# A decoder layer's cross attention: tiles 2 to 4 given their own order of work on three engines

### Which function is being tuned?

```python
x = _layernorm(x + _L0_attn_ref(x, ...))               # state-space mixer, chunks of tokens
x = _layernorm(x + _L0_xattn_ref(x, ctx_1024, ...))    # cross attention, 77 keys, causal mask
x = _layernorm(x + _L0_ffn_ref(x, ...))                # slot experts
...
def _L0_xattn_ref(x, context, q_w, q_b, k_w, k_b, v_w, v_b, o_w, o_b):
    ...
    att = jnp.einsum('bhtd,bhsd->bhts', q, k) / jnp.sqrt(jnp.float32(D))
    att = jnp.where(causal[None, None, :, :], att, -jnp.inf)
    att = jax.nn.softmax(att, axis=-1)
    y = jnp.einsum('bhts,bhsd->bhtd', att, v)
    y = y.transpose(0, 2, 1, 3).reshape(B, T, C)
    return y @ o_w + o_b
...
def _L0_ffn_ref(x, ...):
    ...
    o = q + _mha(q, x, x, ...)     # 16 slots look at all tokens
    ...
    y = jnp.einsum('besf,efd->besd', u * g, e_W2) + e_b2[None, :, None, :]   # one expert per slot
    o = o + y.reshape(Bx, NS, D)
    out = _mha(x, o, o, ...)       # the tokens look at the slots
    return out
```

### What was edited?

For cross tiles 2, 3 and 4 the order of operations is written out anew on PE, DVE and ACT. On PE the scores of tiles 5 and 6 are computed one tile earlier than the usual place (at the ends of tiles 2 and 3), and output projection, slot scores and queries change places. On DVE tiles 2 and 3 have their own lists; the statistics of the late mixer rows 14 and 15 move from the end of tiles 2 and 3 into tiles 3 and 4. On ACT the exponents and query copies of tiles 2 and 3 change places, and row 15's normalisation comes behind the query copy of tile 4. In the DMA queue of SP the load of tile 2's probabilities is issued ahead of the store of x2's transposed blocks.

```diff
@@ -1317,9 +1317,11 @@
                     store_probs(sp, t + 1)
                 if before(t, 1):
                     store_x2(sp, t - 1, 1 - u)
+                    if known(t, 1):
+                        load_probs(sp, t + 1)
                     if not known(t, LAST):
                         store_x2T(sp, t - 1)
-                if ahead(t, 1):
+                if ahead(t, 1) and not known(t, 1):
                     load_probs(sp, t + 1)
                 if before(t, 1) and not known(t, LAST):
                     load_x2T(sp, t - 1, 1 - u)
@@ -1403,20 +1405,37 @@
                     project_last(pe)
                     weigh_tokens(pe, t - 2, u)
                     return
-                if ahead(t, 2):
+                if known(t, 2):
                     score(pe, t + 2, seq(2))
-                if known(t, *range(SEAM)):
+                    queries(pe, t + 3, 1 - u, half + 1 + u)
+                    weigh_values(pe, t, seq(0))
+                    project_out(pe, t)
+                    slot_scores(pe, t - 2, u, half - 1)
+                    score(pe, t + 3, seq(3))
+                    turn_slots(pe, t - 2)
+                    weigh_tokens(pe, t - 2, u)
+                    return
+                if known(t, 3):
+                    weigh_values(pe, t, seq(0))
+                    queries(pe, t + 3, 1 - u, half + 1 + u)
+                    slot_scores(pe, t - 2, u, half - 1)
+                    project_out(pe, t)
+                    turn_slots(pe, t - 2)
+                    score(pe, t + 3, seq(3))
+                    weigh_tokens(pe, t - 2, u)
+                    return
+                if ahead(t, 2) and not known(t, SEAM):
+                    score(pe, t + 2, seq(2))
+                if known(t, 0, 1):
                     queries(pe, t + 3, 1 - u, half + 1 + u)
                 weigh_values(pe, t, seq(0))
                 if before(t, 2):
                     slot_scores(pe, t - 2, u, half - 1)
-                if ahead(t, 3) and not known(t, *range(SEAM)):
+                if ahead(t, 3) and not known(t, 0, 1):
                     queries(pe, t + 3, 1 - u, half + 1 + u)
-                if before(t, 2) and not known(t, *range(SEAM)):
+                if before(t, 2):
                     turn_slots(pe, t - 2)
                 project_out(pe, t)
-                if known(t, *range(2, SEAM)):
-                    turn_slots(pe, t - 2)
                 if before(t, 2):
                     weigh_tokens(pe, t - 2, u)
             tiles(pe, step)
@@ -1472,23 +1491,23 @@
                     norm_factors(act, t)
                     scale_rows(act, t, u, half)
                     return
-                if t < EARLY:
+                if t < SEAM - 1:
                     take_queries(act, t + 3)
                 take_yT(act, t)
-                if t < EARLY:
+                if t < SEAM:
                     exponents(act, t + 2)
-                if EARLY <= t < SEAM:
+                if t == SEAM - 1:
                     take_queries(act, t + 3)
                 if t >= 2:
                     slot_exponents(act, t - 2, u)
-                if ahead(t, 2) and t >= EARLY:
+                if ahead(t, 2) and t >= SEAM:
                     exponents(act, t + 2)
                 if t >= 2:
                     take_slotsT(act, t - 2)
+                if ahead(t, 3) and t >= SEAM:
+                    take_queries(act, t + 3)
                 if t in LATE_ROWS:
                     first["normalise"](act, LATE_ROWS[t])
-                if ahead(t, 3) and t >= SEAM:
-                    take_queries(act, t + 3)
                 if t == FIRST_PIECE + FIRST_RING:
                     act.wait_ge(mix["x1_turned"], CHUNKS)
                     for w in range(2):
@@ -1551,6 +1570,26 @@
             first["residual"](dve, END)
 
             def step(t, u, half, seq):
+                if known(t, 2):
+                    turn_probs(dve, t + 1)
+                    turn_x2(dve, t - 1, 1 - u)
+                    take_scores(dve, t + 2, False)
+                    denominators(dve, t + 2)
+                    residual(dve, t, u)
+                    slot_maxima(dve, t - 2, 0)
+                    slot_sums(dve, t - 2, u, 0)
+                    return
+                if known(t, 3):
+                    turn_probs(dve, t + 1)
+                    add_tokens(dve, t - 3, 1 - u, 0)
+                    turn_x2(dve, t - 1, 1 - u)
+                    take_scores(dve, t + 2, False)
+                    first["norm"](dve, LATE_ROWS[t])
+                    slot_maxima(dve, t - 2, 0)
+                    denominators(dve, t + 2)
+                    residual(dve, t, u)
+                    slot_sums(dve, t - 2, u, 0)
+                    return
                 if known(t, LAST - 2):
                     turn_probs(dve, t + 1)
                 if before(t, 3):
@@ -1565,6 +1604,8 @@
                     take_scores(dve, t + 2, False)
                 if before(t, 1) and not known(t, LAST):
                     turn_x2(dve, t - 1, 1 - u)
+                if isinstance(t, int) and t in LATE_ROWS:
+                    first["norm"](dve, LATE_ROWS[t])
                 if known(t, LAST):
                     take_late_x2T(dve, nc.vector.tensor_copy, LAST - 1, 1)
                 if before(t, 2):
@@ -1581,8 +1622,6 @@
                     scale_last_half(dve)
                     return
                 residual(dve, t, u)
-                if isinstance(t, int) and t + 1 in LATE_ROWS:
-                    first["norm"](dve, LATE_ROWS[t + 1])
                 if isinstance(t, int) and t in LATE_TURNS:
                     first["turn_rows"](dve, LATE_TURNS[t])
             tiles(dve, step)
```

### What did one profiled run look like?

One profiled execution on the slowest core, in us unless ns is written; L12 is line 12 of the kernel. 1 busy time (PEld: TensorE's weight loads), 2 busy tenths in 40 slices (PEclk: granted clock), 3 DMA queues, 4 the chain that ended last, 5 costly groups with the idle time before them and its releaser, 6 DMA issues.

```text
span 1478.0 us, 25849 instructions
## 1 busy us (share of the span) xinstructions
PE 1314.2 (89%) x10117; PEld 773.0 (52%) x10117; DVE 731.9 (50%) x1450; ACT 442.8 (30%) x1159; POOL 218.3 (15%) x182
## 2 busy tenths in 40 slices
PE   7999999999998899999999989877667766779998
PEld 4777777777675676767777554211111111126553
DVE  1655666666786778788888742000000000004665
ACT  2335443444323434434444330000000000002544
POOL 1122210222021222122222210000000000002221
PEclk9999999999999999999999999887877778789999
DMA  9452443432567698788887678999999999994773
GB/s 344 162 158 54 118 116 87 127 105 83 156 178 226 208 296 232 230 245 235 252 243 238 185 272 349 416 416 427 426 424 427 426 428 424 426 418 143 220 230 119
DMA packets 133353, 379.50 MB, mean 257 GB/s; under 512 B 15675, under 2 KB 52667, under 8 KB 116104
## 3 DMA queue, kind: packets, MB, share of 16 engines
q1 hardware_dynamic: 128456, 363.51, 69.9%
q10 hardware_dynamic: 4800, 14.68, 3.1%
HBM read 310.77 MB, written 67.37 MB: 256 GB/s over the span
## 4 chain that ended last, share of the span: by engine, by line
PE 58%; DMA 25%; DVE 7%; issue 2%; ACT 2%; SPq 1%; POOL 1%; ACTq 0%; DVEq 0%; POOLq 0%
DMA all_ring<-in_e_Wg 21%; PE mxw_bank L184 10%; PE mix_scores L730 7%; PE mxw_bank L982 5%; PE mix_scores L1759 4%; PE mxw_bank L1019 4%; PE mxw_bank L2243 4%; PE mxw_bank L1048 4%; PE mxw_bank L1067 2%; PE mix_scores L1782 2%; PE mix_scores L2276 2%; PE mxw_bank L2276 2%; PE mxw_bank L1009 1%; DMA all_space<-scratch_probs 1%; PE mxw_bank L722 1%
## 5 line engine op out<-in xcount | busy, mean ns | idle before, releaser
L1759 PE MATMUL mix_scores<-all_ring,all_space 128*32 128x512 f32 x968 | 150.4, 722 | 76.3 <-DMA all_ring<-in_e_W 38.1
L1809 DVE TENSOR_TENSOR all_space<-all_space 128x512 f32<-128x512 f32 x16 | 11.1, 694 | 380.6 <-ACT all_space L1818 380.6
L184 PE MATMUL mxw_bank<-all_ring,all_space 128*128 128x256 f32 x768 | 179.8, 388 | 1.7 <-DMA all_space<-in_WinT 1.7
L184 PEld LDWEIGHTS mxw_bank<-all_ring,all_space 128*128 128x128 f32 x768 | 145.3, 193 | 33.3 <-issue 10.8
L1818 ACT ACTIVATE all_space<-mix_scores 128x512 f32<-128x512 f32 x32 | 19.1, 597 | 409.4 <-PE mix_scores L1768 409.4
L1759 PEld LDWEIGHTS mix_scores<-all_ring,all_space 128*32 128x32 f32 x968 | 31.2, 120 | 179.4 <-DMA all_ring<-in_e_Wg 68.1
L254 DVE SCALAR_TENSOR_TENSOR all_ring<-all_ring,all_space 128x256 f32<-128x256 f32 x192 | 84.5, 482 | 76.6 <-ACT all_ring L203 74.3
L1782 PE MATMUL mix_scores<-all_ring,all_space 128*32 128x512 f32 x480 | 112.7, 735 | 10.2 <-DVE all_space L1812 10.2
L1242 POOL TENSOR_TENSOR all_space<-all_space,all_more 128x1232 f32<-128x1232 f32 x32 | 72.6, 2268 | 326.9 <-DVE all_more L1157 326.9
L1019 PE MATMUL mxw_bank<-all_space 128*128 128x512 f32 x248 | 113.1, 599 | 2.1 <-ACT all_space L1135 2.1
L730 PE MATMUL mix_scores<-all_space,all_ring 128*128 128x512 f32 x240 | 105.4, 592 | 0.0
(11 more groups left out here) (313 smaller groups left out, 2061.2 us busy)
## 6 DMA issues: line engine op xcount, KB each, us to landing
all_ring<-in_e_W SPq DMA_DIRECT2D x55, 2048.0 KB, 24.7
all_ring<-in_e_Wg SPq DMA_DIRECT2D x28, 2048.0 KB, 26.2
scratch_probs<-all_more SPq DMA_DIRECT2D x32, 768.0 KB, 3.5
all_space<-scratch_probs SPq DMA_DIRECT2D x64, 256.0 KB
all_ring<-in_xT SPq DMA_DIRECT2D x8, 1024.0 KB, 9.2
all_ring<-scratch_rates SPq DMA_DIRECT2D x64, 128.0 KB, 4.3
all_z<-in_x SPq DMA_DIRECT2D x16, 512.0 KB, 5.2
scratch_x1T<-all_more SPq DMA_DIRECT2D x128, 64.0 KB, 1.8
```

The source lines that it names most:

```text
L184: last = nc.tensor.matmul(bank[:, i * BT:(i + 1) * BT], hold["win"][:, k, m * P:(m + 1) * P], hold["xT"][b % 2][:, k, :], start=(k == 0), ...
L1759: last = nc.tensor.matmul(bank[w][q * ROWS:(q + 1) * ROWS, :], hm[u][:, k, :], weights[k % 2][:, q * FQ:(q + 1) * FQ], start=(k == 0), sto ...
```

### How long did it take before?

| | |
|---|---|
| time before, median of 3 | 1476.79 us (1472.14 to 1482.0) |
| the profiled execution: its time, its span | 1479.82 us, 1478.0 us |
| TensorE busy | 1314.2 us, 89% of the span |
| VectorE busy | 731.9 us, 50% |
| ScalarE busy | 442.8 us, 30% |
| GpSimd busy | 218.3 us, 15% |
| chain that ended last | PE 58%, DMA 25%, DVE 7% |

### Faster or slower?

New time over old: 0.9956, so close to no change.

| | before | after |
|---|---|---|
| time, median of 20 runs each | 1478.71 us (1472.14 to 1486.59) | 1471.59 us (1465.0 to 1481.21) |
| ratio of the times | | 0.9956, 95% interval 0.9939 to 0.9973 |
| profiled execution: its time, its span | 1479.82 us, 1478.0 us | 1470.9 us, 1469.1 us |
| TensorE busy | 1314.2 us | 1308.5 us |
| score block of tile 4 to that of tile 7 | 56.69 us | 49.05 us |

What follows compares the result with a forecast made beforehand. The prediction took TensorE, mostly busy with short waits, to bound the cross tiles. Of at most 16.1 us, less 3 for waiting left and 3 for clock, about 10 us were won: 1467 us, from 1460 to 1477.

Steps and rivals of the forecast that it cites:

- the bound and the ceiling: Tiles 2 to 4: TensorE ends each tile; at most 56.69 less 40.62, 16.1 us, can be won, 11.7 us of it idle.
- the clock: Tiles 2 to 4: the rest beside 11.7 us idle goes with granted clocks of 0.93, 0.97, 0.85; 3 us left unwon.
- the idle time that is left: Tiles 2, 3 and 4: about 1 us of TensorE waiting was expected to stay in each.
- the slot softmax's round: VectorE and ScalarE, tiles 2 to 4: filling it with output projection and next tile's score block covers most remaining waiting.
- the load: Tile 2's value weighting waits 1.99 us for the probabilities' load, queued behind x2's transposed stores; it now goes first.
- that the gain reaches the end: Expert stage: its 76.3 us wait for weights moves up whole, since the cross stage's end starts that stream.
- slow rival: Shifted tiles meet probabilities' transfers badly: 1 us more waiting in each of 27 tiles, 1494 us; slower by over 1%: 0.04.
- the three named waits: TensorE, tiles 2 to 4: 1.99 us for probabilities, 1.16 for token sums, 2.33 for ScalarE's query copy, each cause moved.

### Why was the prediction right in its range, and which terms were off?

The measured 1471.59 us lies between the forecast 1460 and 1477 us, 4.6 us above the point of 1467. The change lowers the time by 0.44% (interval 0.27% to 0.61%), 7.1 us between the medians; the forecast was about 10 us.

**The main cause.** In the trace the stretch from the score block of tile 4 to that of tile 7, which holds the work that the change touches, falls from 56.69 to 49.05 us: TensorE waits 5.64 us in it for 11.72, and the same matmuls take 43.41 us for 44.97. The larger part goes with the late mixer rows, and among them with ScalarE's normalisation of row 15, which stood ahead of tile 4's query copy, for which TensorE's token weighting waits. From tile 4's value weighting to the next score block TensorE took 17.49 us before and 13.06 us after; over ten traced kernels it took 16.53 to 17.49 us in the four with the normalisation at its old place and 11.94 to 13.06 us in the six with it behind the copy, whatever else they changed. With the late rows (this normalisation and VectorE's statistics) and the load moved alone, and no engine's list otherwise reordered, the stretch is 48.62 us, all of the whole change's gain there, and the time falls by 0.34% (0.15% to 0.52%). With only the rows put back into the whole change the stretch rises by 3.25 us to 52.30. This is shown for the stretch; the time by itself does not single the rows out, as said at the end.

**Right: the bound and the ceiling.** The forecast took TensorE's waits as the limit and 16.1 us as the most that could be won. The stretch gave 7.64 us, and no kernel tried gave more than 8.07. The forecast's split of the 16.1 into 11.7 us of waiting and 4.4 us of lower clock is a little off, since the two tiles that it measured against wait 0.75 us themselves: it is 10.6 and 5.5 us.

**Right: the clock.** Of the 4.4 us beside the idle time, which the forecast put down to lower clocks, it expected about 1.4 back. Busy time fell by 1.56 us. The largest piece that stayed is a new one: tile 2's output projection took 5.40 us for 3.59 before, at a granted clock of 0.67, behind two waits of 0.83 and 0.72 us; the same eight matmuls take 3.60 us at 1.00 in tile 4. It is not the price of the new order each time: behind the same wait of 0.72 us the projection took 3.70 us in three other traced kernels with that order of tile 2, and 5.17 us in a fourth. The Trainium skill, "TensorE: Matmul & The Clock Gate", Part 1, describes a gate that lets the engine run at 2.4 or 1.2 GHz by how busy it has lately been. The trace agrees, with slot scores in 3.79 us at a granted 0.50, the lower of the two, right after a wait of 0.98 us, and in about 2 us otherwise.

**Off: the idle time that is left.** This is the term that was mis-sized. The forecast left 1 us of waiting to each of the three tiles, 3 us; 5.64 us stayed, 4.12 in tile 2, none in tile 3 and 1.51 in tile 4. The step that failed is the claim that the new order, with output projection and early score blocks in the slot softmax's round over VectorE and ScalarE, would cover most of what the moved rows and load leave. In tile 3 the round's 2.10 us are gone. In tile 2 TensorE still waits 2.10 + 0.47 us for it, and 0.72 us for ScalarE ahead of the output projection, a wait that the forecast did not count: before, the slot scores stood between value weighting and output projection. With the score blocks of tiles 5 and 6 put back to their usual places the stretch was 49.04 us, the same, and the time ratio 0.9968 lies within the interval of the whole change. The new order alone, without the rows and the load, won 1.96 us of the stretch.

**Open: the load.** The forecast gave it most of a wait of 1.99 us. With the load put back behind the stores in the whole change, that wait was 0.71 us, the stretch 48.62 us and the ratio 0.9961: nothing lost. That is one execution, and the wait varies: in the six traced kernels with the load behind the stores it was 0.55 to 2.65 us, and in the four with it first 0.83 us once and otherwise none. From the score block of tile 4 to tile 4's value weighting TensorE took 35.23 to 35.99 us in those four and 38.20 to 40.54 us in five of the six; the sixth is the kernel with only the load put back. So the load's place probably carries most of the 3.21 us by which that part shortened (39.20 to 35.99 us), which the time does not confirm. In the kernel after, the stores that now go behind the load hold up VectorE's next transpose by 1.76 us.

**Partly right: that the gain reaches the end.** The stretch won 7.64 us, and 1.65 us of it went again by the score block of tile 31. The forecast's slow rival, 1 us more of waiting in each of the tiles behind, did not come, but a smaller collision did. The two tiles behind the stretch take 31.51 us for 27.08: there, TensorE waits 0.93 us for probabilities and 0.98 us for x2's transpose. That last load is issued at 504.46 us, just ahead of the nine stores of mixer row 14, and takes 6.81 us; the slot scores and the query block behind the waits then run in 3.79 and 4.93 us. With the rows and the load moved alone the wait for the probabilities there was 3.49 us. The kernel before meets a wait of 2.38 us for probabilities one tile later, so up to the score block of tile 10 the loss is only 1.19 us: 100.80 us before, 94.35 us after. The expert stage waits for its weights as long as before (77.9 us for 76.3), so what is left moves its start: its first matmul comes at 891.76 us for 898.64, 6.88 us earlier, of which 1.68 us were there ahead of the stretch (444.57 for 446.25 us) and are no work of the change.

**What stays open.** The time does not split the gain further. The rows and the load moved alone (0.9966), the new order alone (0.9964, interval 0.9941 to 0.9986) and the whole change (0.9956) agree within their intervals, so the two halves seem to overlap rather than add, which their intervals do not prove. All five kernels with the new order lie between 0.9956 and 0.9969, also those with the rows put back, while their stretches go from 48.62 to 54.73 us: by the time alone the order could be the cause as well as the rows. The trace of the new order alone does not show where its 0.36% comes from: it is 1.89 us (0.13%) ahead at the score block of tile 10. Nor is the share of the load beside the rows settled: rows alone 0.9983 (0.9966 to 0.9999), rows and load 0.9966 (0.9948 to 0.9985).

### What carries over to other kernels?

When an engine that is not the bottleneck carries leftover work of an earlier stage, look at what stands behind it in that engine's list, and put the leftover behind whatever the bottleneck waits for; here that, with one load issued earlier, gave the whole shortening of the stretch. Follow the wait when only a part of such work moves: with VectorE's part moved alone (0.9997) the wait that it removed came back as a longer one for ScalarE, 3.45 us for 2.33, and with ScalarE's part alone (0.9993) the time could not be told from the old one either. Waits whose cause is named and moved away can be counted on sooner than waits that a new order is to fill: the three named waits were 5.48 us, and with their causes moved alone the stretch fell by 8.07 us and the time by 0.34%; the filling left 2.57 us of the slot softmax's round in tile 2, added a wait of 0.72 us, and the early score blocks showed no gain. A tile that comes earlier also meets the next collision earlier. And do not read an effect from one trace alone: tile 2 took 16.17 to 20.05 us in four kernels in which its lists are the same.

### What did the runs show of the hardware that was not expected?

A short wait can cost twice: a wait of 2.80 us ahead of a query block was followed by 6.61 us for 32 matmuls that take 3.84 us otherwise, and the granted clock in that block was 0.55. Which wait is followed by a lower clock differs within one execution: after waits of 2.10 us, four token matmuls took 3.65 us in one tile and 1.99 us in the next, at granted clocks of 0.53 and 1.00. It differs between executions too: behind the same wait of 0.72 us the output projection of tile 2 took 5.40 us in the kernel after and 3.70 us in three other kernels with that order.
